# Multiplying the next tile's first three hidden chunks ahead of a tile's last output group

### What is the reference?

```
xn      = layernorm(x)
# branch 1
normed  = xn * rsqrt(max(sum(xn*xn), 1e-12))
counter = sum_m relu(normed @ normed^T)             # one number per token
counter = softplus(counter @ W1 + b1)               # 1024 features per token
a       = concat[xn, counter] @ W2                  # W2: 2048 x 1024
# branch 2
P = xn @ U1                                         # rank 256
H = gelu(P @ V1 + b1)                               # 4096 features
Q = H @ U2                                          # rank 256
f = Q @ V2 + b2
out = x + a + f
```

### Which lines change?

The next tile's first hidden chunks move up.

`hidden(k+1, 0..2)` moves from behind the last of the 8 output groups of tile `k` to before that group. For the first tile the three chunks stay where they were, ahead of the loop. Nothing is added and nothing dropped; the buffers, banks and semaphores are the same.

```diff
@@ rows(k)
                 for h in range(2):
                     u = f_use(k) + 2 * s + h
+                    if s == 3 and h == 1 and k + 1 < NK:
+
+                        for fc in range(3):
+                            hidden(k + 1, fc)
                     f_empty(u)
                     dst = fbank[u % 3]
@@ tensor_program
         e.wait_ge(rel_done, 2 * NCH)
+        for fc in range(3):
+            hidden(0, fc)
+        e.wait_ge(csev_done, 8)
         for k in range(NK):
-            for fc in range(3):
-                hidden(k, fc)
-            if k == 0:
-                e.wait_ge(csev_done, 8)
             for fc in range(32):
                 contract(k, fc)
                 if fc + 3 < 32:
```

### What did one profiled run look like?

How to read it: one execution, slowest core, us unless ns; L and a number is a source line. 1 busy time by engine, 2 the same in 40 slices (tenths; PEclk the granted TensorE clock), 3 DMA queues, 4 the chain that set the end, 5 groups by cost and what they waited for, 6 DMA issues and landing times.

```text
span 736.5 us, 10037 instructions; the slowest of 8 cores (733.7 to 736.5 us)
## 1 busy us (share of the span) xinstructions
PE 667.8 (91%) x3308; PEld 314.2 (43%) x3308; DVE 180.2 (24%) x456; ACT 350.0 (48%) x479; POOL 89.8 (12%) x59
## 2 busy tenths in 40 slices
PE   0786889799698999999999999999999999999997
PEld 0443444455343444444444444444444444444443
DVE  4673766633231111021011102101110210111021
ACT  1734244446706842780684278068337707503700
POOL 0040000008000012102201210220121022012000
PEclk9988999899899999999999999999999999999999
DMA  8679942518800013103202300320240031023002
GB/s 232 172 146 193 185 138 92 189 35 116 143 1 1 1 72 134 39 1 143 100 1 87 130 28 13 137 96 1 86 143 1 28 137 65 1 91 138 1 29 85
DMA packets 24297, 63.21 MB, mean 86 GB/s; under 512 B 2652, under 2 KB 7992, under 8 KB 24248
## 3 DMA queue, kind: packets, MB, share of 16 engines
q1 hardware_dynamic: 16024, 53.13, 21.2%
q0 software_dynamic: 8224, 9.44, 9.3%
HBM read 55.17 MB, written 16.79 MB: 98 GB/s over the span
## 4 chain that ended last, share of the span: by engine, by line
PE 84%; issue 4%; DVE 4%; ACT 4%; DMA 2%; DVEq 0%; SPq 0%; ACTq 0%
PE bank L623 15%; PE bank L613 15%; PE bank L642 15%; PE bank L636 15%; PE bank L558 13%; PE bank L601 4%; PE bank L648 4%; PE bank L533 2%; PE bank L575 1%; DMA w2sb<-x 1%; DVE bst L389 1%; DMA cs<-csum 1%; DVE bst L390 1%; ACT xnfm L322 1%; ACT pfm L316 1%
## 5 line engine op out<-in xcount | busy, mean ns | idle before, releaser
L378 ACT ACTIVATE vj<-bank,fb1c 128x512 bf16<-128x512 f32 x256 | 173.7, 687 | 77.2 <-PE bank L613 74.7
L623 PE MATMUL bank<-vj,u2sb 128*128 128x512 bf16 x512 | 150.9, 379 | 10.8 <-ACT vj L378 9.7
L613 PE MATMUL bank<-pfm,v1sb 128*128 128x512 bf16 x512 | 149.7, 379 | 0.2 <-issue 0.2
L558 PE MATMUL bank<-xnfm 128*128 128x512 bf16 (+3 forms) x640 | 140.3, 368 | 2.4 <-ACT xnfm L322 2.4
L302 POOL TENSOR_TENSOR xo<-xo,b2b 128x1024 f32<-128x1024 f32 x32 | 75.1, 2357 | 434.4 <-DMA xo<-x 434.4
L636 PE MATMUL bank<-w2sb,xnfm 128*128 128x512 bf16 x512 | 121.0, 379 | 0.0
L642 PE MATMUL bank<-w2sb,cf 128*128 128x512 bf16 x512 | 121.0, 379 | 0.0
L510 DVE TENSOR_TENSOR xo<-bank,xo 128x512 f32<-128x512 f32 x64 | 44.3, 691 | 203.8 <-PE bank L648 203.8
L558 PEld LDWEIGHTS bank<-xnfm 128*128 128x128 bf16 x640 | 61.9, 102 | 63.5 <-issue 15.8
L378 ACT ACT_TABLE_LOAD x7 | 9.0, 1283 | 167.2 <-PE bank L613 167.2
L623 PEld LDWEIGHTS bank<-vj,u2sb 128*128 128x128 bf16 x512 | 49.0, 98 | 74.9 <-issue 19.5
(11 more groups left out here) (55 smaller groups left out, 260.5 us busy)
## 6 DMA issues: line engine op xcount, KB each, us to landing
w2sb<-x SPq DMA_DIRECT2D x32, 512.0 KB, 5.2
xo<-x SPq DMA_DIRECT2D x32, 512.0 KB, 3.4
out<-xo SPq DMA_DIRECT2D x32, 512.0 KB, 2.6
w2sb<-W POOLq DMA_DIRECT2D x8, 512.0 KB, 17.2
v1sb<-V POOLq DMA_DIRECT2D x4, 512.0 KB, 20.0
u2sb<-U POOLq DMA_DIRECT2D x4, 512.0 KB, 38.2
crow<-cscr SPq DMA_DIRECT2D x8, 256.0 KB, 3.8
u1sb<-U POOLq DMA_DIRECT2D x1, 512.0 KB, 14.0
```

Of the source, the lines that this page charges most:

```text
L378: e.activation(out=vj[n % 4][:, :], in_=hbank[n % 3][:, :], func=AFT.Gelu_apprx_tanh, scale=1.0, bias=fb1c[:, fc:fc + 1]).then_inc(gelu_do ...
L558: inst = e.matmul(sbank[N % 4][:, 0:w], a[:, dc * 2048 + q * 128:dc * 2048 + (q + 1) * 128], a[:, dc * 2048 + c0:dc * 2048 + c0 + w], star ...
L613: inst = e.matmul(hbank[n % 3][:, :], v1sb[:, c * 4096 + fc * 128:c * 4096 + (fc + 1) * 128], pfm[k % 2][:, c * 512:(c + 1) * 512], start= ...
L623: inst = e.matmul(qbank[rc][:, :], u2sb[:, fc * 256 + rc * 128:fc * 256 + (rc + 1) * 128], vj[n % 4][:, :], start=(fc == 0), stop=(fc == 31))
```

### How long did it take before?

| what | value |
|---|---|
| time, median of 2 runs | 738.69 us (738.58 to 738.79) |
| the profiled execution: its time, its span on the slowest core | 738.04 us, 736.5 us |
| spans of the 8 cores | 733.7 to 736.5 us |
| TensorE (PE) busy | 667.8 us, 91% of the span |
| ScalarE (ACT) busy | 350.0 us, 48% |
| VectorE (DVE) busy | 180.2 us, 24% |
| share of PE in the chain that ended last | 84% |
| mean granted clock of TensorE | 0.979 |

### What did the forecast say?

TensorE was taken to bound the eight tiles. Waits of 9.4 us at six boundaries and 0.3 us at the last tile, 9.7 us in all, come off 738.7 us: 729.0 us, range 727.2 to 732.0.

### What happened to the run time?

New time over old: 0.9865, so faster.

| | before | after |
|---|---|---|
| time, median | 738.69 us | 728.52 us |
| the profiled execution: time, span | 738.04 us, 736.5 us | 728.57 us, 727.0 us |
| first contraction to the start of the last two matmuls, slowest core | 228.10 to 732.10, 504.00 us | 228.28 to 722.64, 494.36 us |

The ratio is 0.9865, with a 95% interval of 0.9853 to 0.9878: the change takes off 9.0 to 10.9 us, 1.2 to 1.5%. The third line of the table leaves out the stage before the tiles, which the change doesn't touch; from there on the trace is 9.64 us shorter. All eight cores agree on this stretch: 503.97 to 504.01 us before, 494.34 to 494.36 us after. One further execution of the changed kernel took 839.71 us, with cores 4 to 7 at a granted clock of 0.82 to 0.84; it is in a slower state, and only executions without that state are compared here.

A forecast was written before the change was run, and what follows sets the result against it.

The forecast's parts named there:

- The size of the wait: Before a tile's first contraction: it starts 1.56 us late at six boundaries, 9.4 us in all.
- the last tile's 0.26 us: At the last tile's start, with no table load, the contraction is only about 0.26 us late.
- That all of it goes: At tile starts: ScalarE finishes in 3.9 us, the contraction would come after about 5.2 us, so the whole wait goes.
- The other side: From the second tile on, the throttle grants TensorE 3% less over 450 us: 13.5 us, about 742.5 us; held unlikely.

### Why was the prediction right?

The main cause: at the start of each tile after the first, TensorE had to wait for ScalarE's first GELU and, at six of the seven, for the load of the GELU table ahead of it; the change puts 18 matmuls, 3.9 us of work that had to be done anyway, into that wait. The trace from the first contraction to the last matmuls shrank from 504.00 to 494.36 us, 9.64 us, and the median time from 738.69 to 728.52 us. The 0.5 us by which the medians differ more than that stretch are placed by no trace here; the forecast of 729.0 us didn't count on them.

- **The size of the wait.** The prediction took it from the starts of the matmuls, not from the idle time that the profile gives. The profile put 1.40 us at each of six tile boundaries, but the contraction began 1.56 us after it could have, because the modelled end of a matmul (0.38 us) reaches over the start of the next (0.22 us later). Six boundaries of 1.56 us and the last tile's 0.26 us (0.28 us by its own starts), which the list of waits doesn't show at all, make 9.6 us, or 9.7 us with the prediction's rounding; the trace gave 9.64 us. The listed idle time alone, 8.4 us, would have come out 1.2 us short.
- **That all of it goes.** The prediction set ScalarE's 3.9 us from the start of the hidden chunks to the end of the third GELU against 5.2 us of TensorE's work until the contraction. After the change the fourth tile's hidden chunks start at 410.43, the GELUs are over at 414.30, and the contraction starts at 415.61 with no gap before it. TensorE's waits for a GELU fell from seven to one, the first tile's, which is not touched.
- **That it is ScalarE's start-up, and not TensorE's order.** With TensorE's order as in the change, but with ScalarE let go only behind the last output group, the kernel took 745.87 us, more than the 737.53 us of the kernel before on the same chip, and the waits for ScalarE with one dip of the clock make up the whole difference from the change. With the old order and only the table load pulled ahead into ScalarE's idle time, it took 729.72 us there.
- **What the wait is made of.** Pulling the table load ahead shortened the tiles by 7.66 us, or 1.28 us at each of six boundaries, the 1.28 us of the load itself. The 1.98 us that the change takes off beyond that are what else lay between the first hidden chunk and the contraction (the hand-overs and the first GELU) and wasn't covered, 0.28 us at each of seven boundaries. The Trainium skill (ScalarE: Activation LUTs, section What ACT_TABLE_LOAD costs) states that every switch to a different table set costs a load of about 1283 ns and a drain of about 1380 ns. The trace agrees on the load (1283 ns on average) but shows no such drain: the GELU started 1.30 us after the load did, and pulling the load ahead gave back its 1.28 us and nothing more.
- **How much has to move.** With only the first hidden chunk ahead of the last output group, the kernel took 728.57 us, the time of the change with three (494.35 us against 494.36 us from the first contraction to the last matmuls): one chunk sets off the table load, and the following ones are needed only 0.86 us after one another, while a GELU takes 0.69 us.
- **The other side.** The prediction held it possible that TensorE, with fewer gaps, would be granted a lower clock, for about 13.5 us. Its granted clock from 228 to 720 us is 1.00, 2.4 GHz, on all eight cores, before and after; on the slowest core TensorE was busy for 412.02 of the 420 us from 300 to 720 us before and for 419.14 after.

### What carries over to other kernels?

Where the bounding engine goes from one stage to the next through another engine, look for that engine's start-up at the boundary (here a table load that came only once its first input was there), and give the first input out early, ahead of the last independent work of the stage before; one chunk was enough. Pulling the table load ahead with a tiny activation of the same function, in the idle time of ScalarE, gave four fifths of it (7.66 of 9.64 us) without touching TensorE's order. Cost such a wait by the starts of the instructions around it: the idle time listed for pipelined matmuls was too small by 0.16 us a time, and a wait of 0.28 us wasn't listed.

### What was not expected of the hardware?

With the order of the change, but ScalarE held back until the last output group was done (745.87 us), TensorE stood still 2.26 us at six boundaries and 0.98 us at the last, but only behind the first of these waits, at the second tile's start, did its clock fall. Stretches of that run from 289 us on, on its slowest core (length, then busy time and instructions of PE, PEld, DVE, ACT and POOL, then TensorE's granted clock, DMA share and GB/s):

```profile
289.00:292.00 3.00, 2.79 (x13) 1.08 (x11) 0.10 (x1) 0.08 (x1) 2.35 (x1) 1.00 0.00 0
292.00:295.00 3.00, 0.95 (x5) 0.50 (x6) 0.59 (x1) 2.99 (x4) 0.00 (x0) 1.00 0.43 175
295.00:298.00 3.00, 3.00 (x10) 1.06 (x9) 0.00 (x0) 1.44 (x3) 0.00 (x0) 0.55 0.46 164
298.00:301.00 3.00, 3.00 (x14) 1.32 (x13) 0.00 (x0) 2.01 (x3) 1.40 (x1) 0.88 0.28 104
301.00:304.00 3.00, 3.00 (x16) 1.35 (x15) 0.00 (x0) 2.30 (x5) 0.95 (x1) 1.00 0.00 0
```

The granted clock is near 0.5, 1.2 GHz, from about 295.4 to 298.8 us, and the matmuls of that time start up to 0.43 us apart instead of 0.22 us:

```profile
294.91 0.69 PE L625 MATMUL bank<-vj,u2sb 128*128 128x512 bf16 x2
295.39 1.06 PE L615 MATMUL bank<-pfm,v1sb 128*128 128x512 bf16 x2
296.25 1.06 PE L625 MATMUL bank<-vj,u2sb 128*128 128x512 bf16 x2
297.10 1.06 PE L615 MATMUL bank<-pfm,v1sb 128*128 128x512 bf16 x2
297.95 0.96 PE L625 MATMUL bank<-vj,u2sb 128*128 128x512 bf16 x2
298.75 0.60 PE L615 MATMUL bank<-pfm,v1sb 128*128 128x512 bf16 x2
```

These five pairs take 3.84 us from 294.91 to 298.75, where five take 2.16 us at full clock: 1.7 us lost. The waits make this run 15.7 us longer than the change, and from the first contraction to the last matmuls it is 17.34 us longer, so these 1.7 us are the rest. Seven of the eight cores show such a dip at this boundary (in the worst of their stretches of 3 us the clock is 0.50 to 0.71) and take 511.70 to 511.73 us over that stretch. Core 6 had the same wait of 2.26 us there, kept its full clock and took 510.02 us, 1.7 us less. Its stretches:

```profile
292.00:295.00 3.00, 2.94 (x14) 1.39 (x15) 0.00 (x0) 2.48 (x5) 0.00 (x0) 1.00 0.46 128
295.00:298.00 3.00, 3.00 (x16) 1.37 (x14) 0.00 (x0) 2.47 (x4) 0.00 (x0) 1.00 0.68 214
```

Why the dip follows the first of the six waits alone and not the five like it, and why one core escapes it, these runs don't tell. The kernel before, with 1.40 us of idle time at that boundary, kept its full clock on all eight cores, so the gain of the change holds nothing of this kind.
